# Splitting the deviations of a layer norm into high and low parts in front of their transpose

## What was changed

The root is taken twice: once as it is, into a fourth column of each tile's 32 columns of `parts`, and once rounded into two columns. VectorE subtracts the rounded deviation from the unrounded one into the third column. The transpose then waits for that subtraction, ScalarE copies the transposed parts to `level` itself, and VectorE's instruction on `level` and the tile `high` are gone.

```diff
             def root(v, g):
                 act.wait_ge(squared, 4 * v + 2 * g + 2)
                 act.wait_ge(counted, 4 * v + 2 * g + 2)
-                three = parts[:, g, :].rearrange("p (j m) -> p j m", m=M)[:, :, 0:3]
-                act.activation(three, mv[:, g, :, 1:2].to_broadcast([P, BANKS, 3]), ACT.Sqrt, bias=eps[:]
-                               ).then_inc(std_done, 1)
-
-            def std_high_part(v, g):
+                act.activation(of_tiles(g, slice(3, 4)), mv[:, g, :, 1:2], ACT.Sqrt, bias=eps[:]).then_inc(std_done, 1)
+                act.activation(of_tiles(g, slice(0, 2)).bitcast(F32R), mv[:, g, :, 1:2].to_broadcast([P, BANKS, 2]),
+                               ACT.Sqrt, bias=eps[:]).then_inc(std_high, 1)
+
+            def levels(v, g):
                 act.wait_ge(std_turned, 2 * v + g + 1)
-                act.activation(high[:, g, :], bank[:, 1 - g, SPARE, 0:P], ACT.Copy).then_inc(std_high, 1)
+                act.activation(level[:, g, :], bank[:, 1 - g, SPARE, 0:P], ACT.Copy).then_inc(level_done, 1)
...
-            def levels(v, g):
+            def std_low_part(v, g):
                 dve.wait_ge(std_high, 2 * v + g + 1)
-                dve.scalar_tensor_tensor(level[:, g, :], high[:, g, :].bitcast(F32), row_of[:, 2:3],
-                                         bank[:, 1 - g, SPARE, 0:P], ALU.mult, ALU.add).then_inc(level_done, 1)
+                dve.tensor_tensor(of_tiles(g, 2), of_tiles(g, 3), of_tiles(g, 0), ALU.subtract).then_inc(std_low, 1)
...
                 if v > 0:
                     add(v - 1, 1, 0)
                     add(v - 1, 1, 3)
+                std_low_part(v, 0)
                 if v + 2 < STEPS:
                     tap(v + 2, v % 2, 1)
                 inverse(v, 0)
-                levels(v, 0)
                 stats(v, 1, 2)
...
                 if v + 2 < STEPS:
                     fill(v + 2, v % 2, 0)
-                levels(v, 1)
+                std_low_part(v, 1)
...
             def turn(v, g):
-                pe.wait_ge(std_done, 2 * v + g + 1)
+                pe.wait_ge(std_low, 2 * v + g + 1)
                 wait_for_bank(v - 1 + g, 1 - g, SPARE)
                 pe.transpose(bank[:, 1 - g, SPARE, 0:P], parts[:, g, :], ident[:]).then_inc(std_turned, 1)
```

More of the change, by code:

```diff
@@ L1393, in convolution_phase @@
         spot = sb("spot", [P, M])
-        row_of = sb("row_of", [P, 3])
+        row_of = sb("row_of", [P, 2])
         shift_h = sb("shift_h", [P, C], F32R)
@@ L1398, in convolution_phase @@
         parts = sb("parts", [P, 2, P])
-        high = sb("high", [P, 2, P], F32R)
         level = sb("level", [P, 2, P], F32R)
@@ L1440, in convolution_phase @@
         std_high = sem("std_high")
+        std_low = sem("std_low")
         level_done = sem("level_done")
@@ L1576, in square, with of_tiles @@
                                accum_out=mv[:, g, j, 1:2]).then_inc(squared, 1)
+            def of_tiles(g, cols):
+                return parts[:, g, :].rearrange("p (j m) -> p j m", m=M)[:, :, cols]
             def root(v, g):
@@ L1628, in _ @@
                     high_part(v + 1, 1 - v % 2, 1)
-                std_high_part(v, 0)
+                levels(v, 0)
                 square(v, 1, 1)
@@ L1637, in _ @@
                 bend(v, 0, 1)
-                std_high_part(v, 1)
+                levels(v, 1)
                 bend(v, 0, 2)
@@ L1703, in variance, with of_tiles @@
                 dve.bn_aggr(mv[:, g, j, :], bn[:, g, j, :]).then_inc(counted, 1)
+            def of_tiles(g, col):
+                return parts[:, g, :].rearrange("p (j m) -> p j m", m=M)[:, :, col:col + 1]
             def inverse(v, g):
                 dve.wait_ge(std_done, 2 * v + g + 1)
-                dve.reciprocal(rstd[:, g, :].unsqueeze(2), parts[:, g, :].rearrange("p (j m) -> p j m", m=M)[:, :, 0:1]
-                               ).then_inc(rstd_done, 1)
-            def levels(v, g):
+                dve.reciprocal(rstd[:, g, :].unsqueeze(2), of_tiles(g, 3)).then_inc(rstd_done, 1)
+            def std_low_part(v, g):
                 dve.wait_ge(std_high, 2 * v + g + 1)
-                dve.scalar_tensor_tensor(level[:, g, :], high[:, g, :].bitcast(F32), row_of[:, 2:3],
-                                         bank[:, 1 - g, SPARE, 0:P], ALU.mult, ALU.add).then_inc(level_done, 1)
+                dve.tensor_tensor(of_tiles(g, 2), of_tiles(g, 3), of_tiles(g, 0), ALU.subtract).then_inc(std_low, 1)
             def add(v, g, j):
@@ L1734, in _ @@
             done(dve.tensor_copy(row_of[:, 1:2], spot[:, 1:2]))
-            done(dve.tensor_scalar(row_of[:, 2:3], spot[:, 2:3], -1.0, None, ALU.mult))
             done(dve.tensor_scalar(scaled[:], shift_l[:].bitcast(F32), row_of[:, 1:2], None, ALU.mult))
```

## The program it belongs to

```python
    y = lax.conv_general_dilated(x, conv_w, window_strides=(1,), padding='VALID', ..., feature_group_count=c)
    y = y + conv_b[None, :, None]
    mu = jnp.mean(y, axis=-1, keepdims=True)
    var = jnp.mean(jnp.square(y - mu), axis=-1, keepdims=True)
    ln = (y - mu) * lax.rsqrt(var + LN_EPS) * ln_gamma + ln_beta
    act = jnp.where(ln >= 0, ln, NEG_SLOPE * ln)
    out = jnp.mean(act, axis=1)
```

## Where the time went without the edit

| what | before |
|---|---|
| median of 3 runs | 5117.13 us (5116.3 to 5118.24) |
| the profiled execution, its own time | 5113.18 us |
| its span | 5111.1 us |
| PE busy | 4759.1 us (93%) |
| DVE busy | 4378.2 us (86%) |
| ACT busy | 3613.4 us (71%) |
| POOL busy | 2396.3 us (47%) |
| DVE in 3500 to 4000 us | 488.22 us of 500 |
| ACT in 3500 to 4000 us | 446.47 us of 500 |
| PE in 3500 to 4000 us | 460.91 us of 500 |
| TensorE clock in 3500 to 4000 us | 1.00 of full speed |

### One profiled run, no edit

How to read it: one execution, slowest core, us unless ns; L and a number is a source line. 1 busy time by engine, 2 the same in 40 slices (tenths; PEclk the granted TensorE clock), 3 DMA queues, 4 the chain that set the end, 5 groups by cost and what they waited for, 6 DMA issues and landing times. The chain is left out here.

```text
span 5111.1 us, 74776 instructions
## 1 busy us (share of the span) xinstructions
PE 4759.1 (93%) x23400; PEld 3559.3 (70%) x23400; DVE 4378.2 (86%) x7661; ACT 3613.4 (71%) x7804; POOL 2396.3 (47%) x1637
## 2 busy tenths in 40 slices
PE   7999899999999999699999699999999999999997
PEld 6888788888888888476767466556555655555654
DVE  4334399999999999599999799999999999999998
ACT  3333388888888888333434398888888988898987
POOL 1000000000000000334433288998989898989897
PEclk9999999999999999799999799999999999999999
DMA  5665543343333433334434344444444435354534
GB/s 189 214 214 190 169 98 88 96 98 85 98 97 86 100 95 88 118 111 142 133 127 130 104 132 148 133 150 149 150 147 148 152 130 167 130 167 133 165 133 136
DMA packets 471081, 682.56 MB, mean 134 GB/s; under 512 B 99873, under 2 KB 230945, under 8 KB 470690
## 3 DMA queue, kind: packets, MB, share of 16 engines
q1 hardware_dynamic: 470690, 677.79, 43.0%
HBM read 476.33 MB, written 201.33 MB: 133 GB/s over the span
## 5 line engine op out<-in xcount | busy, mean ns | idle before, releaser
L1807 PE MATMUL p_bank<-p_g_h,p_win 128*128 128x512 f32 (+1 forms) x3328 | 1418.1, 426 | 114.3 <-DVE p_total L1722 83.7
L1807 PE MATMUL p_bank<-p_g_l,p_win 128*128 128x512 f32 (+1 forms) x3328 | 1316.8, 396 | 0.0
L1537 POOL TENSOR_TENSOR p_total<-p_total,p_bent 128x512 f32<-128x512 f32 x800 | 1132.4, 1426 | 168.7 <-ACT p_bent L1610 168.7
L1807 PEld LDWEIGHTS p_bank<-p_g_h,p_win 128*128 128x128 f32 (+1 forms) x3328 | 630.9, 190 | 472.2 <-issue 277.9
L1527 POOL TENSOR_TENSOR p_g_l<-p_full,p_g_h 128x512 fp32r<-128x512 f32 (+1 forms) x416 | 713.8, 1716 | 79.4 <-ACT p_g_h L1571 72.8
L613 DVE TENSOR_REDUCE p_nmax<-p_score 128x1 f32<-128x1024 f32 x512 | 624.8, 1220 | 122.0 <-PE p_score L492 122.0
L430 POOL TENSOR_TENSOR p_res<-p_folded,p_rinv 128x256 f32<-128x256 f32 x128 | 78.7, 615 | 1387.5 <-DVE p_rinv L633 1386.6
L580 ACT ACTIVATE p_e_h<-p_turned 128x512 fp32r<-128x512 f32 x1024 | 556.7, 597 | 232.5 <-PE p_turned L504 232.2
L1807 PEld LDWEIGHTS p_bank<-p_g_l,p_win 128*128 128x128 f32 (+1 forms) x3328 | 633.6, 190 | 102.3
L620 DVE TENSOR_TENSOR p_e_l<-p_turned,p_e_h 128x512 fp32r<-128x512 f32 x1024 | 655.7, 682 | 11.1 <-ACT p_e_h L580 2.1
L570 ACT ACTIVATE p_expd<-p_score,p_nmax 128x1024 f32<-128x1024 f32 x512 | 574.4, 1122 | 10.9 <-DVE p_nmax L613 10.9
(11 more groups left out here) (190 smaller groups left out, 8135.7 us busy)
## 6 DMA issues: line engine op xcount, KB each, us to landing
p_win<-chosen SPq DMA_DIRECT2D x416, 256.0 KB, 2.8
p_win<-chosen SPq DMA_DIRECT2D x416, 192.0 KB, 3.1
p_f_win<-feat_rows SPq DMA_DIRECT2D x208, 256.0 KB, 3.7
p_f_win<-feat_rows SPq DMA_DIRECT2D x208, 192.0 KB, 4.1
p_x_tok<-in_x SPq DMA_DIRECT2D x16, 2048.0 KB, 9.4
qk_hi<-p_qk_out SPq DMA_DIRECT2D x64, 512.0 KB, 2.7
qk_lo<-p_qk_out SPq DMA_DIRECT2D x64, 512.0 KB, 3.6
v_split<-p_v_out SPq DMA_DIRECT2D x64, 512.0 KB, 3.2
```

What stands on the lines that cost most here:

```text
L1537: pool.tensor_tensor(row, row, bent[:, g, j - 1, :], ALU.add).then_inc(pool_added, 1)
L1807: ins = pe.matmul(bank[:, g, j, :], win[rows, v % 2, c, t * P:(t + 1) * P], gg[rows, v % 2, c, :], start=c == 0 and part == 0, stop=c == 1 ...
```

## On the chip

The edit cost 1.8% of the run time.

The kernel became slower: 5209.13 us (median of 4 runs, 5207.76 to 5213.45) against 5116.72 us of the kernel before beside it, a ratio of 1.0181 (95% interval 1.0168 to 1.0194), or 92.4 us.

The account below looks back on a forecast made before the run. ScalarE and VectorE were taken to pace each other, with the second group's order deciding: losses of 0.75 us a step with long fill and 0.3 us otherwise, mean 0.5 us over some 205 steps, about 100 us, giving 5215 us, range 5145 to 5265.

Parts of the forecast that it names:

- a wait ahead of a transpose stops ScalarE too: Second group's copy: ScalarE stands for most of a microsecond, as the transpose before it now needs the subtraction behind VectorE's fill.
- ScalarE was nearly without idle time: Convolution stage before the change: ScalarE and VectorE pace each other, both nearly without idle time, about 10.5 us a step.
- The second group's delay: Second-group copy on ScalarE: starts at about 3510.8 instead of 3509.74, behind fill and subtraction; work behind it moves about 1.05 us.
- the order in the second group decides: Second group's transpose: needed only the root, now needs the subtraction behind VectorE's fill, which ends at 3510.14; this order decides.
- slack of 0.6 us: First group's transpose: waited for the additions some 0.6 us beyond the root, set against the added root and subtraction.
- The split over the steps: Loss per step: about 0.75 us where the fill takes 1.23 us, about 0.3 us where it is some 0.5 us shorter.
- the terms given, 1.05 + 0.21 + 0.15 - 0.6: Step with long fill: second-group delay 1.05, first group's second root 0.21, subtraction 0.15, less slack 0.6; given as about 0.75 us.
- the forecast 100 us: Whole convolution loop: a mean loss of 0.5 us over some 205 steps, about 100 us.
- The small term: The small subtraction put on VectorE for each group, estimated at 0.1 to 0.15 us.
- The second root: ScalarE, each group: a second root like the first, which held it 0.21 us, so 0.42 us a step.
- The way to a faster kernel: ScalarE finds slack, VectorE alone sets the step and gives some 80 us back: 5035 us; chance of faster 0.13.
- the 43.5 us of idle time: VectorE: idle time in all before its levels of 0.326 us, which the change was to take away with them.

## Review

### Why the prediction was right in its time and wrong in some of its steps

The main cause is the small subtraction on VectorE that the change put in front of the transposes, for the larger part the one of the first group. Without both subtractions, both roots kept, the kernel took 5129.65 us instead of 5209.13 us: 79.5 us of the 92.4 us. With only the second group's transpose freed of its subtraction it took 5192.75 us, 16.4 us less than the kernel after and still 63.1 us more than without any (both subtractions' time on VectorE is in this). With no subtraction and one root in place of two it took 5110.26 us, 19.4 us less than with two, so that is the second root's share there; with all subtractions kept the second root was worth 20.3 us (5188.79 us), with the second group's transpose freed 34.8 us (5157.95 us). What then remains of the change, levels written by ScalarE and two fewer instructions on VectorE, is worth about 5 us (ratio to the kernel before 0.9988, 95% interval 0.9978 to 0.9998).

A step below is one turn of the convolution loop, from one copy of the second group's transposed deviations on ScalarE to the next. In 112 of some 206 steps GpSimd also scales a finished image (steps with scaling).

- **The time and the direction held.** 5215 us, range 5145 to 5265, was forecast, 5209.13 us came. That a wait ahead of a transpose stops ScalarE too, held: TensorE stood 158.7 us ahead of its transposes instead of 61.1 us. That ScalarE was nearly without idle time did not hold: before the change it was busy for 446.47 of 500 us.
- **The second group's delay held in kind and was too large in size.** The prediction let its copy start 1.05 us later because transpose and copy now follow the fill, VectorE's preparation of later features. From root to copy it became 1.54 us where it was 0.89 us: 0.65 us. The forecast took the fill at 1.23 us, as in the trace before; in that step of the kernel after it took 0.98 us.
- **The step that failed: that the order in the second group decides, and slack of 0.6 us behind the first group's root swallows its second root and its subtraction.** The slack was read as the time for which the first group's transpose waits for VectorE's additions after the root. But the subtraction stands behind these additions on the same engine, so it comes on top of that wait: in a step without scaling the transpose started 0.45 us behind the end of the additions, and 0.15 us where it was freed of the subtraction. With the first group's transpose freed alone, and both subtractions still run, such a step fell at full clock from 10.84 to 10.52 us, and with no subtraction at all it took 10.51 us; with the second group's transpose freed alone it stayed at 10.86 us. In these steps the first group's wait is the whole cost of the subtractions. In a step with scaling, the second group freed alone gave 10.87 us, against 11.00 us with both waits and 10.55 us with no subtraction; what the second group's wait holds there by itself is not shown. Moving the second group's subtraction ahead of the fill gave nothing (5208.87 us): VectorE then stood 0.38 us a step for the second root.
- **The split over the steps was off, and the mean was near in part by luck.** Forecast were 0.75 us where the fill is long and 0.3 us elsewhere (the terms given, 1.05 + 0.21 + 0.15 - 0.6, make 0.81 us); measured were 0.47 us in steps with scaling, in which the fill was long before, and 0.42 us in the others. The first lost less by the shorter fill, and root to first-group copy even went from 1.42 to 1.27 us; in the others it went from 1.29 to 1.34 us. The mean of about 0.45 us, times some 206 steps, is close to the forecast 100 us in part because a second group's delay that was too large stands against a first group's that was taken as covered.
- **The small term was too small.** The subtraction was put at 0.1 to 0.15 us. It takes 0.15 us alone, but 0.252 us in the mean, and 0.32 us where it began before GpSimd's addition had ended at 3541.50 us and itself ended at 3541.53 us. The Trainium skill, in "SBUF — State Buffer", section "Who interferes with whom", says that a VectorE instruction with two inputs in SBUF contends with a GpSimd instruction that reads SBUF, and that the order of issue decides which of them blocks. The trace agrees: the subtraction, which began second, ended within 0.03 us of the addition.
- **The second root was sized right and placed wrong.** It starts 0.20 us behind the first, as forecast from 0.21 us, but two of them in 206 steps, 82 us, cost only some 20 us, and 35 us at most in the runs, for the engine waits anyhow. The Trainium skill, in "ScalarE: Activation LUTs", section "What ACT_TABLE_LOAD costs", gives some 280 ns and 0.833 ns an element for an activation with a bias from memory, and an overlap of about 93 ns; the trace agrees in the main with 302 ns for 4 elements and 287 ns for 8, 0.20 us apart.
- **The way to a faster kernel was added up too low, and did not come.** Some 0.2 us less on each of 407 levels make the 80 us by themselves, without the 43.5 us of idle time that were to go as well. Without the subtractions and the second root the rest of the change gave 5 us.

How much of the cost is the wait for the subtraction, and how much its time on VectorE, isn't settled for the steps with scaling: both kernels that kept all subtractions and took the first group's transpose off them fell to TensorE's lower clock there.

### What to carry to other kernels

An instruction of 0.15 us costs what its place makes of it: between two engines that hand over to each other it adds its place in the queue, its wait and a hand-over to every turn. Slack that ends with an engine's work does not cover an instruction that stands behind this work on the same engine. Before one moves work in front of a hand-over, each consumer that now waits for it has to be followed; where two such waits lie in one loop, taking one away shows only what the other leaves, here 16 us for one and 79.5 us with both subtractions gone. A small operation with both inputs in SBUF is a poor thing to put on VectorE in front of a hand-over while GpSimd is at long additions: here it grew from 0.15 us to 0.3 to 0.5 us, and in one kernel to 1.22 us.

### What the runs showed of the hardware

- A subtraction of 128 x 4 elements took 0.15 us alone and 1.22 us when it started 0.16 us behind a GpSimd addition of 128 x 512, and ended with it.
- With the first group's transpose freed, TensorE's granted clock fell from its upper level, 2.4 GHz, to its lower, 1.2 GHz, after the engine had stood 1.84 us in a step with scaling, and the loss grew: that step took 12.16 us. The two kernels in which this happened, which wait for less, took 5311.80 and 5382.41 us.
- With its second group's transpose waiting for less, the kernel did not give VectorE the time back: its large tap grew from 1.114 to 1.733 us in the mean, as it then ran beside GpSimd, about the 1.757 us that it took before the change.
